# Moving a head's first output transposes to step 5 and its value jobs to steps 6, 7, 9 and 11

**Profile.** How to read it: one execution, slowest core, us unless ns; L and a number is a source line. 1 busy time by engine, 2 the same in 40 slices (tenths; PEclk the granted TensorE clock), 3 DMA queues, 4 the chain that set the end, 5 groups by cost and what they waited for, 6 DMA issues and landing times.

```text
span 1681.4 us, 23380 instructions; the slowest of 8 cores (1677.7 to 1681.4 us)
## 1 busy us (share of the span) xinstructions
PE 1589.9 (95%) x9034; PEld 780.4 (46%) x9034; DVE 482.2 (29%) x1061; ACT 366.4 (22%) x496; POOL 68.6 (4%) x132
## 2 busy tenths in 40 slices
PE   3888998989999899999999999999999999999999
PEld 2543555555555444444444444444444444444444
DVE  5655444454444566211111111111111111111111
ACT  2542555555556311100000000110000000000000
POOL 1000001000000000000000000000000000000000
PEclk9999999999999999999999999999999999999999
DMA  9631325111132692435374547464434092939210
GB/s 243 196 88 42 57 54 87 29 29 21 28 45 52 121 230 101 94 32 47 29 63 39 50 39 63 40 55 38 46 34 42 0 97 66 92 84 103 75 53 32
DMA packets 33098, 115.04 MB, mean 68 GB/s; under 512 B 3744, under 2 KB 6112, under 8 KB 28640
## 3 DMA queue, kind: packets, MB, share of 16 engines
q0 software_dynamic: 18432, 60.83, 34.3%
q1 hardware_dynamic: 14560, 52.73, 9.5%
HBM read 233.08 MB, written 16.78 MB: 149 GB/s over the span
## 4 chain that ended last, share of the span: by engine, by line
PE 88%; DVE 4%; issue 3%; DMA 3%; ACT 2%; DVEq 0%; SPq 0%; ACTq 0%; POOL 0%; POOLq 0%
PE PS L1022 20%; PE PS L1002 20%; PE PS L1008 20%; PE PS L835 7%; PE PS L984 6%; PE PS L844 3%; PE PS L854 3%; PE PS L898 3%; PE PS L919 3%; PE PS L800 2%; DMA WKVA<-wkva 2%; DMA RES<-xq 1%; PE PS L781 1%; PE PS L879 1%; DMA X<-xq 0%
## 5 line engine op out<-in xcount | busy, mean ns | idle before, releaser
L1002 PE MATMUL PS<-X2T,W 128*128 128x512 bf16 x1536 | 347.2, 379 | 1.1 <-DVE RES L611 1.1
L1008 PE MATMUL PS<-X2T,W 128*128 128x512 bf16 x1536 | 347.2, 379 | 0.0
L663 DVE SCALAR_TENSOR_TENSOR FUSE<-PS,CF,SIL 128x512 bf16<-128x512 f32 x96 | 72.1, 751 | 589.8 <-PE PS L1008 581.3
L1002 PEld LDWEIGHTS PS<-X2T,W 128*128 128x128 fp8e4 x1536 | 150.2, 98 | 182.2 <-issue 1.5
L1008 PEld LDWEIGHTS PS<-X2T,W 128*128 128x128 fp8e4 x1536 | 150.3, 98 | 181.3
L729 ACT ACTIVATE P<-PS,NEGB 128x1024 bf16<-128x1024 f32 x192 | 172.7, 902 | 150.4 <-PE PS L898 145.2
L766 ACT ACTIVATE SIL<-PS,CF 128x512 bf16<-128x512 f32 x96 | 66.0, 688 | 584.6 <-PE PS L1002 584.6
L1022 PE MATMUL PS<-WDa,FUSE 128*128 128x512 fp8e4 x768 | 166.1, 379 | 1.2 <-DVE FUSE L663 1.2
L1022 PE MATMUL PS<-WDb,FUSE 128*128 128x512 fp8e4 x768 | 166.1, 379 | 0.0
L835 PE MATMUL PS<-XQT,WQ 128*128 128x512 bf16 x512 | 134.5, 383 | 1.3 <-ACT XQT L693 0.9
L1022 PEld LDWEIGHTS PS<-WDa,FUSE 128*128 128x128 bf16 x768 | 75.0, 98 | 92.1 <-issue 1.6
(11 more groups left out here) (121 smaller groups left out, 1072.1 us busy)
## 6 DMA issues: line engine op xcount, KB each, us to landing
W<-gu POOLq DMA_DIRECT2D x48, 512.0 KB, 8.8
X<-xq SPq DMA_DIRECT2D x8, 1024.0 KB, 13.4
WQ<-wq POOLq DMA_DIRECT2D x16, 512.0 KB, 5.5
X<-xo SPq DMA_DIRECT2D x8, 1024.0 KB, 5.4
WO<-wo POOLq DMA_DIRECT2D x16, 512.0 KB, 9.9
RES<-xq SPq DMA_DIRECT2D x8, 1024.0 KB, 14.8
res_scr<-RES SPq DMA_DIRECT2D x8, 1024.0 KB, 5.3
RB<-res_scr SPq DMA_DIRECT2D x32, 256.0 KB, 3.9
```

The lines of the kernel that those rows point to most:

```text
L663: e.scalar_tensor_tensor(FUSE[:, io * 1024 + qb * 512:io * 1024 + qb * 512 + 512], bank(2 * (f % 3) + 1), USC[:, io:io + 1], SIL[f % 3][:, ...
L1002: mm = e.matmul(bank(2 * (f % 3)), W8[io % 4][:, c * 128:(c + 1) * 128], X2T[:, c * 1024 + qb * 512:c * 1024 + qb * 512 + 512], start=(c = ...
L1008: mm = e.matmul(bank(2 * (f % 3) + 1), W8[io % 4][:, 2048 + c * 128:2048 + (c + 1) * 128], X2T[:, c * 1024 + qb * 512:c * 1024 + qb * 512 ...
```

**Starting point.**

| | before |
|---|---|
| median of 3 runs | 1682.87 us (1682.58 to 1682.89) |
| the profiled execution, its time | 1683.09 us |
| its span, slowest core (core 7) | 1681.4 us (cores 1677.7 to 1681.4) |
| PE (TensorE matmul) busy | 1589.9 us, 95% |
| DVE (VectorE) / ACT (ScalarE) busy | 482.2 us, 29% / 366.4 us, 22% |
| granted TensorE clock, mean | 0.993 to 0.995 on every core |
| PE share of the chain that ended last | 88% |

**Task.**

```python
# layer 0, x is (4, 2048, 2048); 16 heads of 128; latent width 512
h = layernorm(x)
lat = rmsnorm(h @ wkv_a_w.T, norm_w)
kv = lat @ wkv_b_w.T
q = (h @ wq_w.T + wq_b).reshape(B, S, 16, 128)          # 64 of 128 columns get rope
k, v = split(kv)                                          # the same rope on k
attn = softmax(where(tril, q @ k.T / sqrt(128), -inf))
x = x + (attn @ v).reshape(B, S, 2048) @ out_w.T + out_b
g = layernorm(x)
wq8 = lambda w: w.astype(float8_e4m3fn)
f = silu(g @ wq8(gate_w) * gate_scale) * (g @ wq8(up_w) * up_scale)
x = x + f @ wq8(down_w) * down_scale
```

**Patch.** The transposes of the first half of head h, O(h, 0), are put into step 5 and not 6. There they come ahead of that step's six Q matmuls. In heads 0 to 11 the four V jobs go to steps 6, 7, 9 and 11 and not 6, 8, 10 and 11: two still stand in steps that follow one another, now 6 and 7; the third is now in the step of Y; between the third and the fourth a step is free. Nothing else differs; the work itself is the same.

```diff
         if h < 12:
-            for i, st in enumerate((6, 8, 10, 11)):
+            for i, st in enumerate((6, 7, 9, 11)):
                 side.setdefault(st, []).append(("V", h // 4 + 1, 4 * (h % 4) + i))
...
         if h > 0 and s == 4:
             put(s, ("O", h - 1, 1))
-        if s == 6:
+        if s == 5:
             put(s, ("O", h, 0))
```

**Estimate beforehand.** PE was taken to set the pace in the heads, with short stops at PSUM bank 7. Terms 30 - 13 - 7 - 3 gave 7 us, following starts 12; 10 was taken: 1673 us, range 1667 to 1679.

**After the run.** Faster: a run takes 0.56% less time than it did.

| | before | after |
|---|---|---|
| median | 1682.89 us (5 runs) | 1674.14 us (5 runs) |
| ratio to before, 95% interval | | 0.9944 [0.9926, 0.9962], about 9.4 us less |
| span of the profiled execution, slowest core | 1681.4 us | 1672.4 us |
| mean of the spans of the 8 cores | 1679.0 us | 1669.9 us |
| PE busy | 1589.9 us | 1590.2 us |

A forecast was written before the change was run, and what follows sets the result against it.

The forecast's parts named there:

- The waits for the eviction of O disappear: Heads 0 to 11, first V job: 12 stops for ScalarE's eviction of O(h, 0), 20.4 us, go; head 15's projection job, 1.7 us.
- A new wait for ON: Step 5 of all 16 heads: the O job stands first and waits for ON, some 0.8 us per head, 13 us.
- The fourth value job's wait for the third's eviction: Over 12 heads: about 0.71 us each, 8.5 us, goes; 0.6 us each returns behind Y's VectorE chain, 7 us.
- Y loses cover: At Y: the V job that covered its wait for DG is gone, perhaps 0.2 us each, up to 3 us lost.
- The sum: Whole change, by the terms: 30 us removed less 13, 7 and 3 us added, leaving 7 us gained.
- second sum: Gain found by following one head's order through by starts: about 1.0 us a head, 12 us.
- The phases behind the heads only start earlier: Phases after the heads: nothing else should change there; the change is worth what happens to the heads' stops at bank 7.
- The other side: O stop over 1.2 us a head (19 us), wait behind Y's chain 1.2 us (14 us): 1688 us; chance of slower 0.04.

**Why the prediction was right.**

The forecast was 1673 us (1667 to 1679, 0.88 for faster). Measured: 1674.14 us, 0.9944 [0.9926, 0.9962] of before, about 9.4 us less.

The main cause of the gain is the O move. With the transposes of a head's first half alone moved from step 6 to step 5 the kernel took 0.9939 [0.9923, 0.9955] of the time before; with the value jobs (V) alone moved it took 1.0004 [0.9993, 1.0015]. The O move frees PSUM bank 7 in time: in 12 heads the first value job had waited 1.7 us each (20.4 us) for ScalarE to evict the transposes, and head 15's projection job once for 1.7 us. What it gives back is 11.8 us of new waits, because the transposes now reach TensorE before VectorE has scaled their input ON.

Point by point:

- **The waits for the eviction of O disappear (20.4 + 1.7 us).** Right: both rows are gone, since the eviction now ends at 436.92 us and the value job behind it starts at 438.24. Their length, which the forecast did not explain, was one exponential and one eviction in ScalarE's order (1.11 + 0.59 us), not the eviction alone.
- **A new wait for ON of 0.8 us a head, 13 us in all.** Right: the row of waits has 0.7 us a head, 11.8 us in 16 heads. By starts of matmuls (how much later they come than without the stop, where the row counts only from the modelled end of the matmul before) it is 0.87 us in most heads and 14.4 us in all. It is a full cost. With the transposes put behind the six query matmuls of the same step, the kernel took 0.9875 [0.9857, 0.9893] of the time before, 11.6 us less than the change by the ratios, and the row was down to 1.0 us.
- **The fourth value job's wait for the third's eviction (0.7 us, 8.5 us) goes, 0.6 us behind Y's chain comes back (7 us).** Y is the last matmul of the next head's softmax bound, and a chain of small VectorE instructions follows it. Right: the wait is 0.5 us now. The rows had 9.2 us of such waits in the 12 heads, a little more than the forecast took; 6.7 us are left, 2.5 us less.
- **Y loses cover, up to 3 us.** Right in kind: its recorded wait for its input DG rose from 0.9 to 2.8 us. With the point above the value jobs' move is worth 2.5 - 1.9 = 0.6 us in records, and nothing in time.
- **The sum.** The terms gave 7 us with rounded-up losses. With the sizes in the wait rows they give 22.1 + 9.2 - 11.8 - 6.7 - 1.9 = 10.9 us, 1.5 us above the measured 9.4. These rows count each stop short, the gains too. By starts the O move's part is 24.3 us removed (the matmuls behind the transposes came 2.06 to 2.17 us after them in 13 places, and 0.22 us where nothing had to be waited for) and 14.4 added, which leaves 9.9 us, and the heads as a whole became 9.8 us shorter. The forecast's second sum, following one head's order by starts, gave 12 us, at 1.0 us a head. The weight loads for the keys, one to a head, came 0.9 us a head closer together, and the last heads, without value jobs, lost 1.3 us where this second sum had them at nothing: in four heads there the wait for ON (2.9 us) buys only head 15's 1.7 us. These two make up the excess in the 12 us. That 10 was taken between the two sums, and lay so near, was partly luck.
- **The phases behind the heads only start earlier.** Right: the plain projection matmuls started at 567.1 and not 576.2 us, 9.1 us earlier, and the span of the slowest core ended 9.0 us earlier.
- **The other side (both new waits larger, 1688 us)** did not come: VectorE reached ON at once, and the wait behind Y's chain was 0.5 us, not 1.2.

What the forecast did not see is that the waits of the value jobs can be removed without a gain. VectorE goes from Y's chain to the last eviction of bank 7 with only short gaps. With the third value job moved ahead of that chain the fourth stopped waiting, and 7.8 us of waits appeared at the next head's first key job instead (0.9933 [0.9918, 0.9949], not told apart from the change). Whether this holds for every place of the third and fourth value jobs was not tried; the places that were, (6, 8, 10, 11), (6, 7, 9, 11) and (6, 7, 8, 11), all came out alike with the transposes in step 5.

**What to carry to other kernels.**

When jobs share a PSUM bank, read the wait for the bank as the whole line in front of the eviction on its engine, not as the eviction's duration, and put between two tenants work that is at least as long. A job moved earlier to free a bank may outrun its own input; put it behind work in the same step that needs nothing new, and both ends are covered almost wholly (here 9 us became 21, with 0.1 to 0.2 us a head left at the bank). To size a short stop, compare starts of matmuls with and without it: here the row of waits showed 0.71 us where the start had slipped by 0.87. Before a wait between two jobs is counted as a gain, see what the evicting engine does next: if it is busy in one piece up to a later eviction, the wait only moves to the next user of the bank.

**What the runs showed that was not expected.**

With the third value job moved from step 9 to step 8, ahead of Y's chain, a wait of 0.5 us a head taken from the fourth, and Y's 0.2 us with it, came back as 0.65 us a head at the key job behind them (7.8 us in 12). There an engine that is 29% busy over the span (VectorE) sets the pace for about 4.5 us in each of these heads: from Y's matmul at 443.48 us its own work runs with only short gaps to the eviction that ended at 447.80, and the key job started at 448.05. In the changed kernel VectorE's stretch is as unbroken, from 443.67 to 448.65 us, but TensorE shows no wait in the last 2 us of it: the fourth value job there starts at 446.83, and the key job, at 448.90, comes just as its bank is free.
